# LoRA padding on ScalarE, two pairs' remainders on VectorE, and late row groups placed by DMAs, in a quantized-weight product

### What does this kernel compute?

```python
lora_delta = lora_B @ lora_A * (LORA_ALPHA / LORA_RANK)
cb = codebook / jnp.clip(jnp.max(jnp.abs(codebook)), 1e-08)
scale = jnp.exp(scale_log)
wg = (weight + lora_delta).reshape(O, I // GROUP, GROUP)
normalized = wg / scale
thresholds = (cb[:-1] + cb[1:]) * 0.5
quantized = cb[jnp.searchsorted(thresholds, normalized, side='left')]
w = stop_gradient(quantized - normalized) + normalized
w_eff = (w * scale).reshape(O, I) + lora_delta
x = x + x @ w_eff.T                                  # L0
x = x + einsum('bct,bcd->bdt', x, weights[condition])  # L1
```

### What does the change do?

- The clearing of rows 64 to 127 of `lora_sb` goes from VectorE to ScalarE, ahead of the clearing of `blocks`. One more warm-up product.
- `turned_pick` is laid out as row group, half, channel (block order), so that a block is read in one run. VectorE's turn writes it so.
- The late row groups (8 to 15) are placed in `blocks` by four DMAs inside SBUF on SyncE's queue, issued between the loads of `x` pairs 3 and 4, after the turn; ScalarE placed them before, ahead of rounding pair 0.
- For pairs 6 and 7 `z_lo` is no longer made by `less_high` and ScalarE but by one subtraction on VectorE each (PSUM minus `z_hi`), put into its work on weight tile 1.
- `turn(0)` moves from behind pair 6 to between the two row groups of pair 7, and ScalarE raises links 1 and 2 of tile 1 before it copies output tile 0.

```diff
--- before.py
+++ after.py
@@ -31,9 +31,8 @@
 KINDS = 2 * NE
 NB = 4
 N_OUT = OC * NB
-WARM_UP = 5
+WARM_UP = 6
 HALF_RT = RT // 2
-TURN0_AFTER = 6
 CHAINS = 2
 LINKS = SLOTS // CHAINS
 
@@ -45,6 +44,7 @@
 FIRST_Z_BANK = 2
 OUT_BANKS = (1, 6, 7, 2, 3, 4, 5)
 
+DVE_LOW = (6, 7)
 
 
 def build(nc, x, tokens, weight, levels, lora, experts, out):
@@ -70,7 +70,7 @@
         kind_no = sb("kind_no", [KINDS, P], I32)
         chosen = sb("chosen", [P, P])
         halves = sb("halves", [P, HD * C])
-        turned_pick = sb("turned_pick", [P, HD, 2, RT])
+        turned_pick = sb("turned_pick", [P, RT, 2, HD])
         blocks = sb("blocks", [P, RT, P])
         ident = sb("ident", [P, P])
         minus_ident = sb("minus_ident", [P, P], F32R)
@@ -198,11 +198,10 @@
             return ps[:, OUT_BANKS[n % len(OUT_BANKS)]]
 
         def own_block(q, first):
-            return blocks[q * C:(q + 1) * C, first:first + HALF_RT, q * C:(q + 1) * C
-                          ].rearrange("p r (h d) -> p r h d", h=2)
+            return blocks[q * C:(q + 1) * C, first:first + HALF_RT, q * C:(q + 1) * C]
 
         def turned_block(q, first):
-            return turned_pick[q * C:(q + 1) * C, :, :, first:first + HALF_RT].rearrange("p d h r -> p r h d")
+            return turned_pick[q * C:(q + 1) * C, first:first + HALF_RT].rearrange("p r h d -> p r (h d)")
 
         turn_bank = ps[:, TURN_BANK].rearrange("p (g o) -> p g o", g=G)
         block = ctx.enter_context(nc.Block())
@@ -224,6 +223,10 @@
             load_x(2)
             load_w(1)
             load_x(3)
+            sp.wait_ge(late_blocks_clear, 1)
+            sp.wait_ge(pick_turned, 1)
+            for q in range(PB):
+                sp.dma_start(own_block(q, HALF_RT), turned_block(q, HALF_RT)).then_inc(late_blocks_ready, 16)
             load_x(4)
             load_w(2)
             load_w(3)
@@ -321,6 +324,9 @@
                                             ident[:].rearrange("p (o n) -> p o n", o=1).broadcast_to([P, HALF_RT, P]),
                                             ACT.Copy, scale=0.0)
 
+            nc.scalar.activation(lora_sb[R:].rearrange("p (o n) -> p o n", n=P),
+                                 ident[R:].rearrange("p (o n) -> p o n", o=1).broadcast_to([P - R, (T + O) // P, P]),
+                                 ACT.Copy, scale=0.0).then_inc(lora_padded, 1)
             clear_blocks(0).then_inc(blocks_clear, 1)
             clear_blocks(HALF_RT).then_inc(late_blocks_clear, 1)
 
@@ -334,13 +340,8 @@
             for q in (2, 3):
                 nc.scalar.activation(own_block(q, 0), turned_block(q, 0), ACT.Copy).then_inc(act_blocks_ready, 1)
             keep_delta(0)
-            act.wait_ge(late_blocks_clear, 1)
             for u in range(1, OC):
                 keep_delta(u)
-            for q in range(PB):
-                nc.scalar.activation(own_block(q, HALF_RT), turned_block(q, HALF_RT), ACT.Copy
-                                     ).then_inc(late_blocks_ready, 1)
-
             def round_z(p):
                 act.wait_ge(z_ready, p + 1)
                 nc.scalar.activation(pair(z_hi, p), z_rows_in_psum(p), ACT.Copy).then_inc(z_hi_ready[p], 1)
@@ -370,14 +371,13 @@
 
             for p in range(PAIRS):
                 round_z(p)
-                if p >= 1:
+                if p >= 1 and p - 1 not in DVE_LOW:
                     low_z(p - 1)
-                if p == TURN0_AFTER:
+                if p == PAIRS - 2:
                     high_m(0)
             raise_links(1)
+            raise_links(2)
             copy_out(0)
-            raise_links(2)
-            low_z(PAIRS - 1)
             raise_links(3)
             copy_out(1)
             copy_out(2)
@@ -411,7 +411,7 @@
                 nc.tensor.matmul(ps[:, LORA_BANKS[u]], lbt_sb[:, u * P:(u + 1) * P], la_sb, start=True, stop=True
                                  ).then_inc(lora_ready, 1)
 
-            def make_z(p):
+            def make_z(p, between=None):
                 pe.wait_ge(x_in[p], 16)
                 if p == 0:
                     pe.wait_ge(blocks_clear, 1)
@@ -419,12 +419,14 @@
                     pe.wait_ge(dve_blocks_ready, 2)
                 if p == PAIRS // 2:
                     pe.wait_ge(late_blocks_clear, 1)
-                    pe.wait_ge(late_blocks_ready, PB)
+                    pe.wait_ge(late_blocks_ready, 16 * PB)
                 if p == Z_SLOTS - 1:
                     pe.wait_ge(delta_ready, OC)
                 if p >= Z_SLOTS:
                     pe.wait_ge(z_lo_ready[p - Z_SLOTS], 1)
                 for r in (2 * p, 2 * p + 1):
+                    if r == 2 * p + 1 and between:
+                        between()
                     for g in range(G):
                         last = nc.tensor.matmul(z_bank(r)[:, g], x_sb[:, r, g * P:(g + 1) * P], blocks[:, r],
                                                 start=(g == 0), stop=False, skip_group_check=True)
@@ -464,6 +466,9 @@
                 pe.wait_ge(m_hi_ready, u + 1)
                 if n >= len(OUT_BANKS):
                     pe.wait_ge(out_copied, n - len(OUT_BANKS) + 1)
+                if u == 0 and b == NB - 1:
+                    for p in DVE_LOW:
+                        pe.wait_ge(z_lo_ready[p], 1)
                 if u == 0:
                     for p in (2 * b, 2 * b + 1):
                         pe.wait_ge(z_hi_ready[p], 1)
@@ -495,15 +500,12 @@
                 lora(u)
             pe.wait_ge(ident_ready, 1)
             pe.wait_ge(minus_ready, 1)
-            for p in range(PAIRS):
+            for p in range(PAIRS - 1):
                 make_z(p)
-                if p >= 1:
+                if p >= 1 and p - 1 not in DVE_LOW:
                     less_high(p - 1)
-                if p == TURN0_AFTER:
-                    turn(0)
-            product(0)
-            less_high(PAIRS - 1)
-            for n in range(1, N_OUT - 1):
+            make_z(PAIRS - 1, between=lambda: turn(0))
+            for n in range(N_OUT - 1):
                 product(n)
             for half in range(2):
                 last_half(half)
@@ -527,7 +529,6 @@
             V.memset(halves[KINDS:2 * KINDS], 0.0).then_inc(last_rows_clear, 1)
             V.memset(chosen[2 * KINDS:], 0.0).then_inc(pick_padded, 1)
             V.memset(halves[2 * KINDS:], 0.0).then_inc(pick_padded, 1)
-            V.memset(lora_sb[R:], 0.0).then_inc(lora_padded, 1)
             dve.wait_ge(kinds_numbered, 1)
             dve.wait_ge(tok_in, 16)
             V.tensor_tensor(chosen[0:KINDS], tok_sb[:], kind_no[:], ALU.is_equal).then_inc(chosen_ready, 1)
@@ -573,8 +574,8 @@
                 b = run(V.tensor_tensor(nodes, nodes, high, ALU.min))
                 if s == L // 4:
                     dve.wait_ge(pick_ready, 1)
-                    V.transpose(turned_pick[:].rearrange("p d h r -> p (d h r)"), ps[:, PICK_BANK]
-                                ).then_inc(pick_turned, 1)
+                    V.transpose(turned_pick[:].rearrange("p r h d -> p d h r"), ps[:, PICK_BANK].rearrange(
+                        "p (d h r) -> p d h r", h=2, r=RT)).then_inc(pick_turned, 1)
                     dve.wait_ge(blocks_clear, 1)
                     dve.wait_ge(pick_turned, 1)
                     for q in (0, 1):
@@ -648,6 +649,11 @@
                                 m_hi[:, u].bitcast(F32).rearrange("p (g o) -> p g o", g=G),
                                 ALU.subtract).then_inc(m_lo_ready, 1)
 
+            def low_z(p):
+                dve.wait_ge(z_hi_ready[p], 1)
+                V.tensor_tensor(pair(z_lo, p), z_rows_in_psum(p), pair(z_hi, p).bitcast(F32), ALU.subtract
+                                ).then_inc(z_lo_ready[p], 1)
+
             links = [0]
 
             def cut_first(u, chain):
@@ -722,8 +728,12 @@
                 low_m(u - 1)
                 make_fixed(u)
                 cut_links(u, 1)
+                if u == 1:
+                    low_z(DVE_LOW[0])
                 add_identity(u)
                 cut_links(u, 2)
+                if u == 1:
+                    low_z(DVE_LOW[1])
                 make_eff(u, add_chains(u, cut_links(u, 3)))
             low_m(OC - 1)
```

### What did one profiled run look like?

One profiled execution on the slowest core, in us unless ns is written; L12 is line 12 of the kernel. 1 busy time (PEld: TensorE's weight loads), 2 busy tenths in 40 slices (PEclk: granted clock), 3 DMA queues, 4 the chain that ended last, 5 costly groups with the idle time before them and its releaser, 6 DMA issues.

```text
span 78.5 us, 1129 instructions
## 1 busy us (share of the span) xinstructions
PE 73.3 (93%) x384; PEld 60.5 (77%) x384; DVE 55.0 (70%) x157; ACT 48.2 (61%) x70; POOL 1.9 (2%) x9
## 2 busy tenths in 40 slices
PE   4899999599999999999999999999999999999960
PEld 4644469499999998888887888887888878888950
DVE  4897999999999926496999989999989511000000
ACT  1964779978888898999218695328882333320320
POOL 4500000000000000000000000000000000000000
PEclk9999999999999999999999999999999999999999
DMA  1599999990000000030330303330232032133041
GB/s 20 194 319 374 404 401 387 382 373 22 0 8 0 0 0 0 0 134 0 134 138 8 134 0 141 126 134 22 112 131 104 31 134 104 38 134 134 27 173 67
DMA packets 5526, 9.90 MB, mean 126 GB/s; under 512 B 656, under 2 KB 944, under 8 KB 5520
## 3 DMA queue, kind: packets, MB, share of 16 engines
q1 hardware_dynamic: 5328, 9.77, 33.9%
q10 hardware_dynamic: 192, 0.06, 0.3%
HBM read 5.63 MB, written 4.19 MB: 125 GB/s over the span
## 4 chain that ended last, share of the span: by engine, by line
PE 86%; ACT 6%; DVE 3%; issue 2%
PE ps L452 56%; PE ps L429 14%; PE ps L411 6%; PE ps L436 5%; ACT blocks L341 3%; PE ps L491 3%; PE ps L447 2%; ACT z_hi L346 1%; ACT delta L329 1%; DVE halves L529 1%; DVE halves L527 1%; ACT x_sb L399 0%; DVE chosen L533 0%; DVE lora_sb L530 0%; DVE chosen L528 0%
## 5 line engine op out<-in xcount | busy, mean ns | idle before, releaser
L452 PE MATMUL ps<-z_hi,m_lo 128*128 128x512 f32 (+1 forms) x68 | 17.6, 381 | 0.0
L452 PE MATMUL ps<-z_lo,m_hi 128*128 128x512 f32 (+1 forms) x68 | 17.4, 378 | 0.0
L452 PE MATMUL ps<-z_hi,m_hi 128*128 128x512 f32 (+1 forms) x68 | 17.4, 377 | 0.0
L369 ACT ACTIVATE x_sb<-ps 128x512 f32<-128x512 f32 x15 | 8.9, 593 | 13.4 <-PE ps L452 13.4
L429 PEld LDWEIGHTS ps<-blocks,x_sb 128*128 128x128 f32 x128 | 15.3, 192 | 0.9 <-issue 0.5
L429 PE MATMUL ps<-blocks,x_sb 128*128 128x128 f32 x128 | 15.4, 275 | 0.0
L662 DVE SCALAR_TENSOR_TENSOR kept<-norm,top,raised 128x512 f32<-128x512 f32 x18 | 12.7, 748 | 3.2 <-ACT raised L359 3.1
L452 PEld LDWEIGHTS ps<-z_lo,m_hi 128*128 128x128 f32 x68 | 12.2, 188 | 2.8 <-ACT m_hi L364 0.6
L452 PEld LDWEIGHTS ps<-z_hi,m_hi 128*128 128x128 f32 x68 | 12.4, 188 | 2.4
L452 PEld LDWEIGHTS ps<-z_hi,m_lo 128*128 128x128 f32 x68 | 12.1, 188 | 2.2
L359 ACT ACTIVATE raised<-kept,top_step 128x512 f32<-128x512 f32 x18 | 12.1, 716 | 1.1 <-DVE kept L662 1.0
(11 more groups left out here) (79 smaller groups left out, 57.4 us busy)
## 6 DMA issues: line engine op xcount, KB each, us to landing
x_sb<-in_x SPq DMA_DIRECT2D x8, 512.0 KB, 7.6
out<-x_sb SPq DMA_DIRECT2D x15, 256.0 KB, 2.4
w_sb<-in_weight SPq DMA_DIRECT2D x4, 256.0 KB, 7.2
lora_sb<-in_lora SPq DMA_DIRECT2D x1, 256.0 KB, 3.6
out<-x_sb SPq DMA_DIRECT2D x2, 128.0 KB, 1.9
halves<-in_experts SPq DMA_DIRECT2D x1, 64.0 KB, 2.0
levels_sb<-in_levels ACTq DMA_DIRECT2D x1, 40.0 KB, 1.9
tok_sb<-in_tokens ACTq DMA_DIRECT2D x1, 16.0 KB, 2.2
```

Of the source, the lines that this page charges most:

```text
L369: nc.scalar.activation(out_sb[:, n], out_bank(n), ACT.Copy).then_inc(out_copied, 1)
L452: made = nc.tensor.matmul(dst, mm[:, u, g * P:(g + 1) * P], zz[:, g, n_cols], start=first and g == 0, stop=last and g == G - 1)
```

### What were the times without the change?

| | before |
|---|---|
| time, median of 3 runs | 80.66 us (79.92 to 80.94) |
| time of the profiled execution | 80.32 us |
| its span | 78.5 us |
| TensorE busy | 73.3 us (93%) |
| VectorE busy | 55.0 us (70%) |
| ScalarE busy | 48.2 us (61%) |
| chain that ended last | PE 86%, ACT 6%, DVE 3%, issue 2% |
| TensorE idle before the selection product (4.11 us) | 0.55 us, ended by VectorE's `chosen` |
| weight loads of the LoRA product | 0.34 us each until 8.51 us, 0.19 us from 9.08 us on (the granted clock column says 1.00 throughout) |
| DMA | 9.90 MB, 126 GB/s mean, loads until about 17.7 us at 370 to 400 GB/s |

### What was expected?

TensorE was taken to bound the kernel, through its stream's start, content and feeder stalls. Net gain 1.3 us gave 79.3 us; an earlier fast TensorE, 78.4 us, got half weight: 78.8 us, range 77.8 to 80.0.

### What happened to the run time?

The kernel now needs 3.4% less time.

| | before | after |
|---|---|---|
| time, median | 80.66 us (79.92 to 80.94) | 77.92 us (77.56 to 78.05, 4 runs) |
| ratio to before | | 0.966 (95%: 0.960 to 0.973) |
| span of the profiled execution | 78.5 us | 76.2 us |
| TensorE busy | 73.3 us | 72.1 us |
| VectorE busy | 55.0 us | 56.4 us |

A ratio leaves out the runs that took over 1.5% more than the fastest of their kernel, so it is not the quotient of the two medians.

What follows compares the result with a forecast made beforehand.

Steps and rivals of the forecast that it cites:

- two sums: Whole kernel: 79.3 us from a net gain of 1.3 us, or 78.4 us if TensorE is also fast earlier.
- an earlier clock: TensorE's start: fast before 9.08 us, it gains about 1.3 us, of which VectorE's chain passes on 0.9 us; chance half.
- A step that failed: Before pair 0's first subtraction: four DMAs take 2.71 us of late row groups off ScalarE, ending 0.90 us idle; gain 0.9 us.
- a slow first subtraction: First subtraction of a rounded part on TensorE: 0.73 us against 0.46 us, some 0.2 us more gain.
- The step on the stream: Subtractions of pairs 6 and 7 leave TensorE, 2 x 0.46 us; with the earlier start, products run 2.1 us earlier.
- The estimate: At the turn of tile 1, TensorE waits about 0.8 us for VectorE's weights.
- its own two times, 38.5 and 39.6 us: Tile 1's weights: TensorE would want them by 38.5 us; VectorE would have them ready at 39.6 us.
- The risk that did not come: The four DMAs' 1024 pieces of 128 bytes land after 22 us, holding up pair 4 and later inputs; then about 82.5 us.

### Why the prediction held, and where its reasons did not

The forecast was 78.8 us in a range of 77.8 to 80.0 us; 77.92 us was measured, at the low edge. The direction held, some of the reasons did not. The forecast was the middle of two sums, 79.3 us without an earlier clock and 78.4 us with it, and the measured time lies below both. Part of that is scatter: the kernel before had a median of 80.66 us beside this result and of 80.23 and 80.04 us in later comparisons, and the two profiled executions (80.32 and 77.97 us) differ by 2.35 us, not by 2.74 us.

**Main cause: TensorE reaches its higher level earlier.** The prediction left this open at even chances; it came true. It stands behind most of the earlier start of pair 0, which gives 1.37 of the 2.50 us by which the turn of tile 1 ends earlier (41.04 to 38.54 us); the new order of the data, told below, follows close behind with 0.98 us. With one more warm-up product as the only edit of the kernel before, the time fell from 80.04 to 78.73 us (ratio 0.986, 0.981 to 0.991). In the changed kernel with the padding back on VectorE and five warm-ups, the gain shrank from 3.4% to 1.0%. In the changed kernel's trace pair 0 starts 1.37 us earlier (9.43 instead of 10.80 us): 0.33 us because the selection product begins at 3.78 instead of 4.11 us, now that VectorE clears no padding ahead of it, and 1.04 us because that product and the LoRA products take less time.

Eight profiles agree on what the engine did before the level rose. With the idle 0.55 us ahead of the selection product (four profiles), the first weight load of 0.19 us came at 7.34, 8.46, 9.08 and 10.18 us. With that gap closed (four profiles) the level had risen ahead of the first LoRA product in three, whose eight LoRA products took 3.60 to 3.67 us against 5.01 us in the kernel before, and in the fourth, the changed kernel, the first load of 0.19 us came at 6.85 us. The Trainium skill says on the page "TensorE: Matmul & The Clock Gate", Part 1, that "the default state is throttled, and activity releases the throttle", and that the moment varies between runs as the monitor does not start with the kernel. The traces agree with the first: the rise came later in every profile with the idle time at the start. The moment does vary, by 2.8 us among the four kernels with the gap; no run here shows whether the page's reason for that holds. The scatter of the times fits too: the kernels with the gap spread over 0.8 to 1.6 us, those without it over 0.4 to 0.8 us, though of fewer runs. The prediction let VectorE's chain pass on only 0.9 of 1.3 us. That was too little: with the padding back on VectorE and five warm-ups, pair 0 started 2.04 us later than in the changed kernel, and tile 1's turn ended 2.04 us later too.

**A step that failed: the DMAs were given the 0.9 us that the data order brought.** The prediction said that the DMAs inside SBUF take 2.71 us off ScalarE and so end TensorE's wait before its first subtraction, the one for pair 0. That wait did end, but the DMAs were not needed for it. With the block order of `turned_pick` alone the kernel took 79.16 us against 80.04 us. A placement that reads 32 neighbouring elements took 0.41 us on ScalarE; the old one, whose neighbours lay 32 elements apart, took 0.66 us. The four took 1.73 us instead of 2.71 us, and the first subtraction came 3.65 us after the start of pair 0 instead of 4.63 us. With the DMAs taken out of the changed kernel it took 78.05 us, close to its own 77.92 us, and the first subtraction came 0.18 us later against the start of pair 0. The forecast's further 0.2 us from a slow first subtraction did not come either: 0.73 and 0.46 us were read from two different views. In one and the same view the first subtraction took 0.73 us and the later ones 0.71 us, and the start of the next products followed it by 0.57 us before and by 0.55 us after. I had read "transfer moved to a DMA" in the diff and passed over the new order as mere preparation. The Trainium skill, "Advanced Engine Details and Errata", section Memory Cachelines, says that accesses which change the 16-byte line each time pay in SBUF. The old reads stepped 128 bytes each, and 0.66 against 0.41 us agrees with it.

**The step on the stream: the work left TensorE and paid nothing.** The sum let two subtractions of 0.46 us leave TensorE and took most of that back as a wait for VectorE. They did leave. VectorE's two remainders cost 1.13 us each of its time (estimated 1.2 us), its idle 1.67 us and 0.72 us went, and TensorE then waited for tile 1: 1.04 us lost. The estimate was 0.8 us, though its own two times, 38.5 and 39.6 us, lie 1.1 us apart. Both subtractions stood behind the product of pair 7 in TensorE's order, so leaving them out did not bring pair 7 forward, and in the kernels with five warm-ups VectorE's last stretch on tile 1 began only when ScalarE had rounded pair 7. With the remainders put back on TensorE and ScalarE the kernel took 77.96 us against 77.92 us (by the ratios to the kernel before 0.974 against 0.966, with overlapping intervals).

**The same by the traces.** From the first product of pair 0 to the end of tile 1's turn TensorE is at its higher level in all eight profiles, so this stretch does not depend on when the level came. Two places in it differ: the time until the first subtraction, which ScalarE sets, and what TensorE loses at the turn of tile 0 when it gets there before VectorE's weights.

| kernel | pair 0 starts, us | turn of tile 1 ends, us | stretch, us | of it until the first subtraction | lost at tile 0's turn | rest |
|---|---|---|---|---|---|---|
| before | 10.80 | 41.04 | 30.24 | 4.63 | 0 | 25.61 |
| before + block order | 9.91 | 39.38 | 29.47 | 3.65 | 0.20 | 25.62 |
| before + block order + remainders on VectorE | 10.60 | 39.89 | 29.29 | 3.66 | 0 | 25.63 |
| changed, late row groups on ScalarE | 9.05 | 38.34 | 29.29 | 3.66 | 0 | 25.63 |
| changed, padding on VectorE and five warm-ups | 11.47 | 40.58 | 29.11 | 3.49 | 0 | 25.62 |
| changed | 9.43 | 38.54 | 29.11 | 3.48 | 0 | 25.63 |
| changed, remainders on TensorE and ScalarE | 8.61 | 38.59 | 29.98 | 3.49 | 0.90 | 25.59 |
| before + one warm-up | 8.47 | 39.25 | 30.78 | 5.17 | 0 | 25.61 |

The rest is 25.6 us with the remainders on VectorE and without them: they gave nothing. The order gives 0.98 us and the DMAs 0.17 us. With the 1.37 us of the earlier pair 0 that makes the 2.50 us at this turn, to 0.02 us. Behind the turn the changed kernel lost 0.2 us of them, and the span is 2.3 us shorter. The start of pair 0 moves with the level, and so do single profiles by more than the smaller terms: they are read from the stretch, not from the times.

**The risk that did not come.** The small pieces of the four DMAs (1,088 more packets in all) landed by about 14.5 us, and pair 4 started at 17.97 us; no wait for them or for the inputs queued behind them is in the trace.

**What stays open.** The DMAs' 0.17 us rests on two pairs of profiles, as the times cannot tell it from zero. The sixth warm-up closes the gap and adds 0.43 us of work in the same act; no run tells which of the two brings the level forward. Whether moving the padding without the sixth warm-up would do the same wasn't tried. The new place of tile 0's turn, between the two row groups of pair 7, was never tried by itself. The even chance that the prediction gave to the earlier rise could have been higher: the trace before had the loads' change of pace and the gap ahead of it, but only one execution.

### What carries over to other kernels?

Look at the first microseconds for a short gap in TensorE's work: in this kernel 0.55 us of idle time ahead of the first real product went with a median 1.3 us longer, and one more throwaway product took both away. When a diff changes both who moves data and the order in which it lies, price the order by itself from a row of the same operation, since here the order alone did almost all that the DMAs were credited with. Before shortening a stream, look at how far the next input is ahead of it; here it was 0.26 us, and 0.92 us of saved work, which also gave the feeder more to do, bought nothing.

### What did the runs show of the hardware that I had not expected?

VectorE's turn of 128x512 elements took 0.72 us when it wrote its result in one run and 1.05 to 1.08 us when neighbours went 32 elements apart. The same order made the reads cheaper: 0.66 to 0.41 us on ScalarE and 0.36 to 0.28 us on VectorE for 32x256 elements. All eight kernels began to work on TensorE at 1.06 us. In the four with a gap of 0.55 us after the warm-ups the first weight load at the higher level came between 7.34 and 10.18 us; in the four without it the level had come ahead of the first LoRA product (three) or by 6.85 us. In one of these three TensorE then stood idle for 0.35 us, ahead of the LoRA products, and they still took 3.67 us at the higher level.
